# Reordering VectorE's work in a four-layer kernel: the warp in overlapped halves, the last low-rank product first in a pair, the second transposition of x1 one block earlier

## The diff under test

The change reorders VectorE, ScalarE and TensorE; no product, sum or transfer of a pair is added, two small copies of offsets per pair are dropped.

- *The warp in overlapped halves.* `sums` is taken apart into add_column, weigh_rows, next_fractions and add_row, `add_warp` into turn_warp and add_warp. Waits of an instruction for the one ahead of it become waits for a count reached earlier, and products of the next half stand between dependent sums. The second half's products go to a second buffer, `prod_b`, in the room of the experts' staging tile behind the tables in use. All of the first half's products of a pair are now done in the body before (16 of 32 were).
- *Offsets* are loaded from `offs` itself, eight at a time, four loads per half, into registers of their own; `offs_now` is dropped.
- *VectorE's order.* The residuals come first in a body, then low_i_part, then centre(i − 2, 1). low_o_part comes ahead of the last 14 products. In body 0 VectorE also waits until the experts' tables are written out.
- *ScalarE.* The second image's moments (`moments(b, 1)`) move from the end of a body to the next one, behind project_in, and leave their unread output in `beta_b`. The step `language` moves behind the second up block. The weights are made at f = 6, 10, 13 and at the end of the body (before: 5, 8, 11, 15).
- *TensorE.* down_low comes first in a body, ahead of low_i; up_main(1) is cut in two around up_low(0); x1_T(1) stands between down(12) and down(13).
- *Body −1* has an order of its own on VectorE, with one buffer, and ends with all 32 products of the next pair's first half.

```diff
-LOADED = 32
+CHUNK = 8
-        unread = experts[:, cuts_now[-1]:cuts_now[-1] + 8 * D].bitcast(fp32).rearrange("p (k n d) -> p k n d", k=2, n=2)
+        N_PROD = TAPS * TAPS * D // 2
+        prod_b = experts[:, cuts_now[-1]:cuts_now[-1] + 2 * N_PROD].bitcast(fp32)
...
-                def take_offsets(k, w=w, par=1 - q):
-
-                    dve.wait_ge(pix_in[2 * par + k], (w - par) * 24 + 48)
-                    count[0] += 1
-                    v.tensor_copy(offs_now[:, :], offs[:, 2 * par + k, :]).then_inc(dve_chain, 1)
-
-                def load_offsets(h, start, end):
-
-                    v.load(regs[start:end], offs_now[0:1, h * HALF + start:h * HALF + end])
+                def offsets(half, part, w=w, par=1 - q):
+
+                    k, h = half // 2, half % 2
+                    if h == 0 and part == 0:
+                        dve.wait_ge(pix_in[2 * par + k], (w - par) * 24 + 48)
+                    names = [f"offset_{w}_{half}_{part * CHUNK + r}" for r in range(CHUNK)]
+                    window[w, half, part] = [ctx.enter_context(v.register(name)) for name in names]
+                    first = h * HALF + part * CHUNK
+                    v.load(window[w, half, part], offs[0:1, 2 * par + k, first:first + CHUNK])
...
-                def sums(k, h, then=None):
...
+                def add_column(half, b):
+
+                    h = half % 2
+                    taps_of = by_column_tap[0 if only_buffer else h]
+                    if b == 1 and h == 1:
+                        dve.wait_ge(win_used, w * 2 + (half // 2 + 1))
+                    elif b == 1:
+                        dve.wait_ge(dve_chain, made[0])
+                    else:
+                        dve.wait_ge(dve_chain, at_step[half])
+                    at_step[half] = signal(v.tensor_tensor(taps_of[:, 0], taps_of[:, 0], taps_of[:, b], ALU.add))
+
+                def weigh_rows(half):
+
+                    h = half % 2
+                    total = by_column_tap[0 if only_buffer else h][:, 0]
+                    dve.wait_ge(dve_chain, at_step[half])
+                    v.tensor_tensor(total, total, tap_rows[:, 0, :, h * D // 2:(h + 1) * D // 2],
+                                    ALU.mult).then_inc(taps_used, 1)
...
+                if tail:
+                    residual(0)
+                    residual(1)
                 if ffn:
                     low_i_part()
+                if isinstance(i, int) and i == 0:
+                    dve.wait_ge(inputs_out, 16 * (1 + 2 * E))
+                    dve.wait_ge(experts_out, 16 * (1 + OB_COPIES))
+                if warp:
+                    offsets(1, 0)
+                    add_column(0, 1)
+                    offsets(1, 1)
+                    products(1, 0, 4)
                 if there(i, 2):
                     centre(i - 2, 1)
...
                 hidden_low(6)
                 if warp:
-                    products(1, 1, 24, HALF)
+                    if ahead:
+                        offsets(0, 2, w + 1, q)
+                    products(3, 24, HALF)
+                    add_column(3, 1)
+                    if ahead:
+                        offsets(0, 3, w + 1, q)
+                        products(0, 0, 4, w + 1)
+                    add_column(3, 2)
+                    if ahead:
+                        products(0, 4, 8, w + 1)
+                    weigh_rows(3)
+                    if ahead:
+                        products(0, 8, 10, w + 1)
+                    next_fractions(3)
+                    add_row(3, 1)
                 if tail:
                     adapted(0)
-                if warp:
+                hidden_low(7)
+                if warp:
+                    add_row(3, 2)
                     if ahead:
-                        take_offsets(0, w + 1, q)
-                    sums(1, 1, 0 if ahead else None)
+                        products(0, 10, 12, w + 1)
+                    turn_warp(1)
+                    if ahead:
+                        products(0, 12, 14, w + 1)
                     add_warp(1)
-                hidden_low(7)
-                if warp:
                     x1T_low(0)
+                if ahead:
+                    products(0, 14, 18, w + 1)
                 if tail:
                     adapted(1)
                 if warp:
                     x1T_low(1)
                 if tail:
                     centre(c, 0)
-                if ahead:
-                    products(0, 0, 0, 16, w + 1)
                 if ffn:
                     low_o_part()
+                if ahead:
+                    products(0, 18, HALF, w + 1)
...
                 if ffn:
                     project_in()
+                if there(i, 2):
+                    moments(i - 2, 1)
...
-                    hats = {5: (i + 1, 0, 1), 8: (i + 1, 1, 0), 11: (i + 1, 1, 1)}
+                    hats = {6: (i + 1, 1, 0), 10: (i + 1, 1, 1)}
                     if there(i, -2):
-                        hats[15] = (i + 2, 0, 0)
+                        hats[13] = (i + 2, 0, 0)
...
-                if tail:
-                    moments(1)
                 if ffn:
                     project_out()
+                if there(i, -2):
+                    hat(i + 2, 0, 1)
...
+                if tail:
+                    down_low()
                 if ffn:
                     pe.wait_ge(x1T_ready, i * 2 + 2)
...
-                    for f in range(2):
-                        up_main(f)
+                    up_main(0)
+                    up_main(1, 0, KT // 2)
                     up_low(0)
-                if tail:
-                    down_low()
-                if ffn:
+                    up_main(1, KT // 2, KT)
                     up_low(1)
...
                     down(FT - LAG + 2)
-                    down(FT - LAG + 3)
                 if warp:
                     x1_T(1)
                 if ffn:
-                    for f in range(FT - LAG + 4, FT):
+                    for f in range(FT - LAG + 3, FT):
                         down(f)
```

More of the change, by code:

```diff
@@ L1050, in body @@
                 if warp:
-                    products(0, 1, 0, 8)
-                hidden_low(2)
-                if warp:
-                    products(0, 1, 8, HALF)
-                    take_offsets(1)
-                    sums(0, 1, 0)
-                hidden_low(3)
+                    add_column(1, 1)
+                    offsets(2, 3)
+                    products(2, 0, 4)
+                    add_column(1, 2)
+                    offsets(3, 0)
+                hidden_low(3)
+                if warp:
+                    weigh_rows(1)
+                    products(2, 4, 8)
+                    next_fractions(1)
+                    products(2, 8, 12)
+                    add_row(1, 1)
+                    offsets(3, 1)
+                    products(2, 12, 16)
+                    add_row(1, 2)
+                    products(2, 16, 20)
+                    turn_warp(0)
+                    offsets(3, 2)
+                hidden_low(4)
+                if warp:
+                    add_warp(0)
                 if tail:
@@ L1060, in body @@
                 if warp:
-                    add_warp(0)
+                    products(2, 20, 28)
                 if tail:
@@ L1233, in body @@
                 if tail:
-                    moments(0)
+                    moments(c, 0)
                 if warp:
@@ L1396, in up_main @@
                         pe.wait_ge(hidden_hi, i * FT + (f - 1))
-                    for m in range(KT):
+                    for m in range(start, end):
                         for ws, xs_ in PARTS:
```

200 lines of the change are left out of this document (131 added, 69 removed).

## What the kernel has to compute

```
# 1 warp: rotate and shift each image by its own angle, with bilinear weights of four neighbours
x = x + gather(iy0, ix0)*(wy0*wx0) + gather(iy0, ix1)*(wy0*wx1) + gather(iy1, ix0)*(wy1*wx0) + gather(iy1, ix1)*(wy1*wx1)
# 2 feed-forward with low-rank corrections, one common and one picked by the image's expert (of 8)
h = relu(x @ wi.T + 2 (x @ cwi_a.T) @ cwi_b.T + 2 (x @ ewi_a[e].T) @ ewi_b[e].T)            # 512 -> 2048
x = x + h @ wo.T + 2 (h @ cwo_a.T) @ cwo_b.T + 2 (h @ ewo_a[e].T) @ ewo_b[e].T               # 2048 -> 512
# 3 masked pooling: scores = tanh(x @ W1 + b1) @ v, softmax over a prefix, postfix or cloze mask
x = x + softmax(mask(scores)) @ x / count
# 4 adapter of the image's language (of 10), layer norm over the 512 columns
y = x + relu(x @ lW1[l] + b1[l]) @ lW2[l] + b2[l]
out = (y - mean(y)) * rsqrt(var(y) + 1e-5) * gamma[l] + beta[l]
```

## Where the time went without the edit

| | |
|---|---|
| median of three runs | 2106.23 us |
| profiled execution | 2104.73 us, its span 2103.0 us |
| TensorE busy | 1949.9 us, 93% of the span |
| VectorE busy | 1912.7 us, 91% |
| ScalarE, GpSimd busy | 996.4 us (47%), 1055.8 us |
| TensorE's granted clock, mean | 0.983 |

### One profiled run, no edit

One profiled execution on the slowest core, in us unless ns is written; L12 is line 12 of the kernel. 1 busy time (PEld: TensorE's weight loads), 2 busy tenths in 40 slices (PEclk: granted clock), 3 DMA queues, 4 the chain that ended last, 5 costly groups with the idle time before them and its releaser, 6 DMA issues.

```text
span 2103.0 us, 52029 instructions
## 1 busy us (share of the span) xinstructions
PE 1949.9 (93%) x15166; PEld 1300.4 (62%) x15166; DVE 1912.7 (91%) x6474; ACT 996.4 (47%) x2676; POOL 1055.8 (50%) x1066
## 2 busy tenths in 40 slices
PE   5659999999999999999999999999999999999996
PEld 2336666666666666666666666666666666666663
DVE  8888999999999999999999999999999999999942
ACT  2434444454544554555444454544554554444432
POOL 5324654464565555555654564565556555555201
PEclk9879999999999999999999999999999999999998
DMA  9955555565556556555655665556556555654322
GB/s 227 280 139 141 118 140 142 147 164 143 138 133 149 146 135 165 154 140 134 149 141 139 151 160 141 141 135 147 145 137 167 152 136 132 155 139 119 95 79 70
DMA packets 340310, 302.99 MB, mean 144 GB/s; under 512 B 186562, under 2 KB 264460, under 8 KB 339642
## 3 DMA queue, kind: packets, MB, share of 16 engines
q1 hardware_dynamic: 294234, 184.03, 34.5%
q0 software_dynamic: 42624, 109.35, 21.9%
q10 hardware_dynamic: 3168, 6.29, 0.9%
HBM read 273.71 MB, written 65.70 MB: 161 GB/s over the span
## 4 chain that ended last, share of the span: by engine, by line
DVE 58%; PE 24%; issue 11%; DVEq 4%; ACT 1%; DMA 0%; SPq 0%; POOL 0%; ACTq 0%; POOLq 0%
DVE work L888 23%; PE bank L1399 12%; DVE work L902 4%; DVE work L906 4%; PE bank L1437 4%; DVE work L900 4%; DVE work L923 3%; DVEq L884 3%; PE bank L1331 3%; DVE work L846 3%; DVE xs L927 2%; DVE warp_sum L919 2%; DVE x1T L966 2%; DVE hidden_parts L960 2%; PE bank L1255 2%
## 5 line engine op out<-in xcount | busy, mean ns | idle before, releaser
L612 POOL DMA_INDIRECT work<-strips,gather_now x512 | 773.2, 1510 | 158.9 <-issue 136.4
L1399 PE MATMUL bank<-x1T,wiT 128*128 128x256 f16 x6144 | 750.3, 273 | 7.1 <-ACT hidden_parts L1226 7.1
L1437 PE MATMUL bank<-woT,hidden_parts 128*128 128x512 f16 x3072 | 734.6, 381 | 0.0
L888 DVE TENSOR_TENSOR work<-work 128x72 f32<-128x72 f32 x4096 | 681.7, 283 | 13.6 <-ACT work L1117 7.0
L1399 PEld LDWEIGHTS bank<-x1T,wiT 128*128 128x128 f16 x6144 | 595.1, 98 | 147.7 <-issue 38.2
L1224 ACT ACTIVATE hidden<-bank 128x256 f32<-128x256 f32 x512 | 195.5, 382 | 649.4 <-PE bank L1406 488.8
L1437 PEld LDWEIGHTS bank<-woT,hidden_parts 128*128 128x128 f16 x3072 | 279.3, 98 | 296.0 <-issue 1.3
L608 POOL TENSOR_TENSOR gather_now<-group_now,no_offset 128x8 int32<-128x8 int32 x64 | 40.8, 637 | 647.6 <-DVE work L888 636.0
L1226 ACT ACTIVATE hidden_parts<-bank 128x256 f16<-128x256 f32 x512 | 194.5, 380 | 0.0
L960 DVE TENSOR_TENSOR hidden_parts<-hidden,hidden_parts 128x512 f16<-128x512 f32 x256 | 177.3, 692 | 17.2 <-ACT hidden_parts L1226 11.9
L1406 PE MATMUL bank<-low_i,experts 128*128 128x256 f16 x512 | 139.7, 273 | 41.0 <-DVE low_i L942 41.0
(11 more groups left out here) (202 smaller groups left out, 2340.8 us busy)
## 6 DMA issues: line engine op xcount, KB each, us to landing
strips<-in_x_dram SPq DMA_DIRECT2D x64, 532.0 KB
lw<-in_L_cond_W_dram SPq DMA_DIRECT2D x128, 256.0 KB, 3.3
xs<-in_x_dram SPq DMA_DIRECT2D x64, 256.0 KB, 4.1
experts<-ib_dram SPq DMA_DIRECT2D x64, 256.0 KB
gamma_b<-in_L_cond_gamma_dram SPq DMA_DIRECT2D x64, 256.0 KB, 4.7
x<-in_L_cond_beta_dram POOLq DMA_DIRECT2D x64, 256.0 KB, 5.7
out_dram<-y SPq DMA_DIRECT2D x64, 256.0 KB, 2.1
work<-strips,gather_now POOLq DMA_INDIRECT x512
```

The source lines that it names most:

```text
L612: g.indirect_dma_start(out=win[:, k, gi, :], out_offset=None, in_=first_half if isinstance(a, int) and a == 0 else flat, in_offset=bass.In ...
L888: last = v.tensor_tensor(prods[:, :, :, j, :, row].rearrange("p a b g -> p g b a"), seen, wx.unsqueeze(2).broadcast_to([128, NG, TAPS, TAP ...
L1399: t.matmul(b[:, 0:2 * T], wiT[:, ws, m, tile(f)], x1T[:, xs_, m, :], start=(m == 0 and ws + xs_ == 0), stop=False)
L1437: last = t.matmul(down_ps[k][:, :], hidden_parts[:, hs, f % RING, k * T:(k + 1) * T], woT[:, ws, f, :], start=(first and n == 0), stop=False)
```

## Measured

Change in run time: -3.1%.

The changed kernel takes **2042.6 us** (median of 4 runs, 2042.5 to 2043.6), the one before took 2107.9 in the same runs (4, 2104.2 to 2109.7): a ratio of 0.969, 95% interval 0.968 to 0.971. The profiled execution has a span of 2041.0 us against 2103.0.

A forecast was written before the change was run, and what follows sets the result against it. TensorE was taken to bound a pair: 58.1 us of work plus 0.6 of wait. Savings of 58 (28 pairs), 3 (second and thirty-first) and 4 (set-up), 65 us, off 2104.7, plus 1.5, gave 2042 us; range 2022 to 2084.

The forecast's parts named there:

- TensorE bounds a pair at 58.1 us: TensorE's own work per pair without its 2.63 us of waits: 58.1 us, a floor while the products stay.
- VectorE saves 3.6 us of its own: VectorE's broken links and dropped offset copies save 3.6 us a pair, bringing its occupied time from 58.7 to 55.1 us.
- Loads cost nothing: VectorE's 16 register loads a pair, 0.6 us each, run on the sequencer behind queued work and cost nothing.
- the rival, with 16 x 0.6 = 9.6: Each of VectorE's 16 loads holds the engine 0.6 us, so it sets the pace: 2218 us; chance 0.07.
- low_i: At the pair's start VectorE's low_i is done at S + 2.8, needed at S + 3.17: the 1.56 us wait goes.
- the prediction's S: The start of a pair on TensorE, now with down_low in front; other times are counted from it.
- The eviction grows to 0.6 us: TensorE's wait for ScalarE's eviction at the pair's start, behind moments of 1.8 us, grows from 0.37 to about 0.6 us.
- x1_T(1) comes in time: At the pair's end add_warp(1) ends near S + 51.4, TensorE asks near S + 53.9: 2.4 us to spare.
- The gathers are hidden: Image 0's eight gathers take 14 us and a few to land; 25 us lie between window uses, so they are hidden.
- Set-up and first pair, 4 us won: Loads leaving the set-up chain win 4.4 us; with first-pair gains and costs, net 4 us won, bounds −8 and +9.
- One rival: VectorE's lateness moves to x1, where TensorE waits 0.7 to 1.5 us a pair: 2057 to 2082 us; chance 0.18.
- no overlap gained: VectorE operations each wait for an empty pipeline, so dropping waits saves nothing; only copies go: 2084 us; chance 0.06.

The follow-up runs named there:

- e1_linked: Changed kernel with a wait for its own instruction put back after each of the 28 warp steps of a pair on VectorE: 2407.1 us, ratio 1.140.
- e4: Changed kernel with x1_T(1) put back behind down(13), one down block later: 2069.4 us, ratio 0.981.
- e7: Changed kernel with ScalarE's moments(i − 2, 1) moved behind the second group's evictions: 2088.3 us, ratio 0.991.
- e1b: Changed kernel with all 28 waits put back, but each register load that follows a step issued ahead of its wait: 2133.3 us, ratio 1.013.
- e2: Changed kernel with TensorE's old pair start, and low_i_part ahead of the residuals on VectorE: 2077.6 us, ratio 0.984.
- e5: Changed kernel with the last 12 products of image 0's second half ahead of the mask step, freeing its window earlier: 2043.5 us, ratio 0.970.

## Afterwards

### Why the prediction came out, step by step

- **TensorE bounds a pair at 58.1 us: held.** 58.52 in the ordinary pair less 0.38 for the eviction is 58.14.
- **VectorE saves 3.6 us of its own: held.** Its busy time fell from 57.55 to 54.96 us a pair. With its gaps, but without its waits for other engines and for gathers (1.5 us a pair before, 2.4 after), it was occupied for 59.2 us and is now for 56.3: 2.9 us, and 0.7 more are saved and spent again on the load behind the centring. Column sums are followed after 0.86 to 0.87 us instead of 0.98, as written. What was too low is the price of putting the waits back in the new order: e1_linked's expectation took 0.16 us for a product, and with a product behind a step it is 0.24, so 5.4 us and not 3.4.
- **Loads cost nothing: held, but for one.** Behind the centring's own wait one load stands open in each pair, and the next column sum comes 0.7 us late (29 times, 19.8 us in all); VectorE's slack takes it. Where loads do stand behind waits, twelve of them cost 8.7 us a pair; the rival, with 16 x 0.6 = 9.6, had that size nearly right. Its 2218 us went without links; e1_linked has both and took 2407.
- **low_i: right, with 0.07 us to spare and not 0.3.** By the prediction's S (down_low's start, 0.52 us ahead of 1187.58) low_i was ready at S + 3.2, not 2.8; TensorE asked for it at S + 3.27, not 3.17. The step's own list was short: the 14 products, the residuals and the correction took 4.28 us, not 4.0.
- **The eviction grows to 0.6 us: missed.** It stayed at 0.38. ScalarE's moments took 1.81 us, as counted, but its two evictions overlap (0.66 us for both, not 2 x 0.38) and end at S + 4.48, not 4.6, and TensorE could go on at S + 4.15, not 4.05.
- **x1_T(1) comes in time: right in the ordinary pair, and its place is worth 0.76 us a pair by e4.** There add_warp(1) ends at S + 51.1, and TensorE asks for it at S + 53.9: 2.75 us to spare, 2.4 predicted. In pairs with a late gather this slack is used up, and waits of up to 0.2 us are left.
- **The gathers are hidden: missed in 11 pairs.** The step took the mean issue (1.51 + 0.3 us, eight of them, 14 us); a mean hides issues of 6 and 8 us. The room of 25 us was right (freed at 1028.4, first wanted at 1056.39 − 2.88 = 1053.5); a bad gather needs 28.0. Cost 4.1 us in the profiled execution.
- **Set-up and first pair, 4 us won: missed, 0.3 won.** The terms as they stand (4.4 + 3.6 − 2.4 − 2.5) come to 3.1 us, not 4. For the 4.4 the first pair starts 3.05 us earlier. VectorE's saving did what the step says: TensorE's wait for x1 fell from 4.33 us to 0.96. But ahead of low_i now stand the four loads (3.2 us, rows below, not 2.4) and 32 products (5.1), and TensorE, which didn't wait for low_i in the first pair before, stands 4.50 us. Behind that stand six products take 1.49 us where an ordinary pair needs 0.82, for which the step has no term. So the first pair became 2.7 us longer. This number also holds chance: the first of the four loads took from 0.67 us (e4) to 3.27 us (e7) in kernels with the same set-up.

```profile
131.07 1.41 DVEq L879
...
133.78 0.59 DVEq L879
```

```profile
140.51 0.40 PE L1542 MATMUL bank<-low_i,experts 128*128 128x256 f16 x1 [4.50 <-DVE low_i L977]
140.70 1.49 PE L1535 MATMUL bank<-x1T,wiT 128*128 128x256 f16 x6
```

- **Second and thirty-first pair 3 us, the end nothing, ±1.** 1.1 and 1.6 us, and 1.5 us at the end: 1.1 more than counted, and the end beyond its bound.

The sum held because the 28 pairs carry it (57.5 of 62, 58 predicted); beyond them the first pair came out 3.7 us under its term, the end a little over. In the pairs two misses nearly cancel, which is luck: the eviction that didn't grow left the ordinary pair 0.13 us under 58.65, and the late gathers put 4.1 / 28 = 0.15 us back on the mean. One rival's range doesn't follow from its own pairs: 59.4 to 60.2 us a pair, set against 58.65 and 2042, give 2063 to 2085 and not 2057 to 2082.

Of the rivals, "no overlap gained" falls with e1b: the same operations in the same order take 61.56 us a pair with their waits and 58.67 without. The Trainium skill ("VectorE: DVE Perf Modes", The DRAIN you can't avoid) says, by a measurement of eight chained copies, that leaving out the semaphores between them saves nothing, though it adds that a next operation which is not held starts earlier. Here the measurement decides: a column sum is followed after 0.86 to 0.87 us without its wait and after 0.98 with it.

### What to carry to other kernels

In this kernel a wait on an engine's own last instruction costs more than the gap that it makes: everything that the sequencer runs itself, register loads and address arithmetic, piles up behind it. Issue such work ahead of the wait, or let the wait stand on an engine instruction; then loads of half a microsecond disappear behind the work already queued. And where two engines hold each other up, price the edits together: here the change without the new pair start gave −33 us, the pair start alone +17, all of it −65, and the edit that rid the changed order of its late pairs put every ordinary pair of e2's order up by 1.9 us.

### What the runs showed of the hardware

- In the changed kernel just over half of the 512 issues of an indirect gather hold GpSimd for 0.9 to 1.0 us. Each ordinary pair has one of 3.5 to 3.6 us, and each long one has one of 6.43 to 6.45 and one of 8.41 to 8.44; the first pair of e5 has one of 9.12. The mean, some 1.5 us, says little here.
- TensorE came out of the set-up at a granted clock of 0.50, the lower of its two levels (1.2 of 2.4 GHz), and had 1.00 from 135.32 us on. From 136.0 us on it stood for low_i, 4.50 us, and it was at 0.50 again from 138.73 to 145.56. So the products behind the stand ran at the lower level, and the stand cost more than its length. In the kernel before, the wait of 4.33 us for x1 at the end of the first pair went the same way (0.50 from 184.72 to 188.13). Stretches of the changed kernel, columns as above:

```profile
131.12:135.32 4.20, 4.20 (x38) 3.19 (x39) 0.63 (x4) 1.92 (x5) 1.72 (x2) 0.50 0.74 249
135.32:138.73 3.41, 0.69 (x6) 0.37 (x4) 3.41 (x23) 0.00 (x0) 0.00 (x0) 1.00 0.20 56
138.73:145.56 6.83, 5.05 (x24) 3.63 (x25) 6.74 (x26) 1.67 (x6) 0.00 (x0) 0.50 0.84 213
```

- A register load of eight registers takes 0.59 to 0.60 us in most cases (median 0.596, longest in the pairs 0.87), up to 2.5 us in the set-up, and up to 3.3 in e7 with the same set-up.
